# Rescheduling a recurrent loop: softmax steps by readiness, compact column sums, one vector pass for two units, attention moved by four transfers

### What does this kernel compute?

```python
Pn = rmsnorm(P, input_norm_w)
k_proj = Pn @ Wk.T
v_proj = Pn @ Wv.T
for _ in range(3):
    sn = rmsnorm(slots, slot_norm_w)
    q_proj = sn @ Wq.T
    scores = jnp.einsum('bkd,bmd->bkm', q_proj, k_proj) * SCALE
    attn = jax.nn.softmax(scores, axis=-2)
    attn = attn / (jnp.sum(attn, axis=-1, keepdims=True) + EPS)
    updates = jnp.einsum('bkm,bmd->bkd', attn, v_proj)
    slots = gru_cell(updates, slots, gru_wih, gru_whh, gru_bih, gru_bhh)
...
x = x + jnp.tanh(g_xattn[0]) * slots
x = x + jnp.tanh(g_ffn[0]) * mixture_of_experts(layernorm(x))   # 16 experts and a shared one, untouched by the change
```

### Which lines change?

The mathematics stays; placement and some forms are changed.

- VectorE's blend of old and new slots (three operations per unit of 128x512) is done once for a group's two units (128x1024), and both units' `z` gates are kept until then in one of two buffers.
- The column sums no longer come from two float32 matmuls of 512 columns that spread the sums over all rows. Eight float32 matmuls, with 128-column blocks of the exponentials as weights and a two-column moving operand, give 16 sums per row. Epsilon and reciprocal act on 128x16 numbers, which are split into a high and a low part, turned by TensorE, and spread by two float32r matmuls. Token norms are spread in the same way.
- The softmax steps stand elsewhere in the order: the norms are turned right after the scores, the column sums stand inside unit (2,0), both halves of the attention are finished in groups 2 and 3 of the same half.
- ScalarE squares the new slots instead of GpSimd. Attention's high and low parts are written to dead buffers (`rms_c`, `expo`) on all 128 rows, and four DMAs of 128 KB per attention half, in place of two, put both parts in place.

The diff, cut to its core ("..." also stands for removed lines that are shown in the kernel above):

```diff
+        pick_group = asb("pick_group", [P, 2, P], F32R)
+        batch_mask = asb("batch_mask", [P, 2])
...
-            tz = lsb("tz", [P, KC, GROUP])
+            tz = lsb("tz", [P, 2, KC, GROUP])
             hb = lsb("hb", [P, KC, GROUP])
             nn = lsb("nn", [P, KC, GROUP])
             pre = lsb("pre", [P, GROUP])
-            dif = lsb("dif", [P, GROUP])
+            dif = lsb("dif", [P, KC, GROUP])
...
-            csum_c = lsb("csum_c", [P, 2, GROUP])
             attn = lsb("attn", [P, PAIRS, 2, 2 * GROUP], F32R)
-            attn_lo = lsb("attn_lo", [P, GROUP], F32R)
...
+            spread = lsb("spread", [P, BLK, P], F32R)
+            rsum = lsb("rsum", [P, 2])
+            ms = lsb("ms", [P, NB])
+            rms = lsb("rms", [P, NB])
+            rms_t = lsb("rms_t", [P, NB])
+            csum_e = lsb("csum_e", [P, NB])
+            rec = lsb("rec", [P, NB])
+            rms_parts = lsb("rms_parts", [P, P])
+            rec_parts = lsb("rec_parts", [P, P])
...
-                def move_low(s, pair, h):
+                def move_attention(s, pair, h):
+                    half = slice(h * GROUP, (h + 1) * GROUP)
                     sp.wait_ge(v_alo, 2 * s + h + 1)
                     for b in range(2):
-                        sp.dma_start(attn[rows_of(1 - b), pair, b, h * GROUP:(h + 1) * GROUP].bitcast(F32),
-                                     attn_lo[rows_of(b), :].bitcast(F32)).then_inc(d_alo, 16)
+                        sp.dma_start(attn[rows_of(b), pair, b, half].bitcast(F32), rms_c[rows_of(b), h, :]).then_inc(d_attn[h], 16)
+                        sp.dma_start(attn[rows_of(1 - b), pair, b, half].bitcast(F32), expo[rows_of(b), half]).then_inc(d_attn[h], 16)
...
-                        pe.wait_ge(a_attn, 4 * it + 2 * pair + g4 % 2 + 1)
-                        pe.wait_ge(d_alo, 32 * (4 * it + 2 * pair + g4 % 2 + 1))
+                        pe.wait_ge(d_attn[g4 % 2], DMA_ATTN * (2 * it + pair + 1))
...
-                    nc.tensor.transpose(rms_b[0:GPP * BLK, 0:P], rms[:, :], ident[:, :]).then_inc(m_rmst, 1)
+                    nc.tensor.transpose(rms_b[:, 0:P], rms_parts[:, :], ident[:, :]).then_inc(m_rmst, 1)
...
                 def column_sums(s):
                     pe.wait_ge(v_rsum, s + 1)
+                    for c in range(2 * BLK):
+                        last = nc.tensor.matmul(csum_t.rearrange("p (b c) -> p b c", b=2)[:, :, c],
+                                                expo[:, c * P:(c + 1) * P], rsum[:, :], start=True, stop=True)
+                    last.then_inc(m_csum, 1)
+                def turn_rec(s):
+                    pe.wait_ge(v_recd, s + 1)
+                    nc.tensor.transpose(rms_b[:, 0:P], rec_parts[:, :], ident[:, :]).then_inc(m_rect, 1)
+                def spread_rec(s):
+                    pe.wait_ge(v_dia2, s + 1)
                     for h in range(2):
-                        nc.tensor.matmul(score[:, h, :], rsum[:, :], expo[:, h * GROUP:(h + 1) * GROUP],
-                                         start=True, stop=True).then_inc(m_csum, 1)
+                        nc.tensor.matmul(score[:, h, :], pick_group[:, h, :], spread[:, :, :].rearrange("p b t -> p (b t)"),
+                                         start=True, stop=True).then_inc(m_rec, 1)
                 def half_iteration(it, pair, softmax, more):
...
                     gru_unit(it, pair, 0, 0)
                     gru_unit(it, pair, 0, 1)
                     if softmax:
                         sum_squares(pe, first_run - 1, 1 - pair, GPP - 1, (v_ms, s))
                         scores(s, 1 - pair, first_run - GPP)
-                    gru_unit(it, pair, 1, 0, (lambda: turn_rms(s)) if softmax else None)
-                    if softmax:
-                        spread_rms(s, 0)
-                    gru_unit(it, pair, 1, 1)
+                        turn_rms(s)
+                    gru_unit(it, pair, 1, 0, (lambda: spread_rms(s, 0)) if softmax else None)
                     if softmax:
                         spread_rms(s, 1)
+                    gru_unit(it, pair, 1, 1)
                     if more:
                         sum_squares(pe, first_run, pair, 0, (v_ms, s + 1))
-                    gru_unit(it, pair, 2, 0)
-                    gru_unit(it, pair, 2, 1)
+                    gru_unit(it, pair, 2, 0, (lambda: column_sums(s)) if softmax else None)
                     if softmax:
-                        column_sums(s)
+                        turn_rec(s)
+                    gru_unit(it, pair, 2, 1, (lambda: spread_rec(s)) if softmax else None)
                     if more:
                         sum_squares(pe, first_run + 1, pair, 1, (v_ms, s + 1))
                     gru_unit(it, pair, 3, 0)
...
-                def gru_unit(it, pair, g4, c, meanwhile=None):
+                def gru_unit(it, pair, g4, c, scales=None, meanwhile=(), after=()):
                     u = it * UNITS + (pair * GPP + g4) * 2 + c
                     act.wait_ge(v_q, u + 2)
...
                     nc.scalar.activation(tr[:, c, :], gate_r[:, :], ACT.Tanh, bias=half_b_rz[:, c:c + 1],
                                          scale=0.5).then_inc(a_r, 1)
                     act.wait_ge(m_z, u + 1)
-                    nc.scalar.activation(tz[:, c, :], gate_z[:, :], ACT.Tanh, bias=half_b_rz[:, 2 + c:3 + c],
+                    nc.scalar.activation(tz[:, g4 % 2, c, :], gate_z[:, :], ACT.Tanh, bias=half_b_rz[:, 2 + c:3 + c],
                                          scale=0.5).then_inc(a_z, 1)
+                    if scales is not None:
+                        scales()
                     act.wait_ge(m_h, u + 1)
                     nc.scalar.activation(hb[:, c, :], gate_h[:, :], ACT.Identity, bias=half_b_hn[:, c:c + 1],
                                          scale=0.5).then_inc(a_h, 1)
-                    if meanwhile is not None:
-                        meanwhile()
+                    for step in meanwhile:
+                        step()
                     act.wait_ge(v_pre, u + 2)
                     nc.scalar.activation(nn[:, c, :], pre[:, :], ACT.Tanh, bias=b_xn[:, c:c + 1]).then_inc(a_n, 1)
+                    for step in after:
+                        step()
                 def slots_high(it, pair, g4):
-                    act.wait_ge(v_new, it * UNITS + (pair * GPP + g4) * 2 + 3)
+                    act.wait_ge(v_new, it * G + pair * GPP + g4 + 2)
                     sl = tokens(pair, g4)
                     nc.scalar.activation(slots_hi[:, :, sl], slots[:, :, sl], ACT.Copy).then_inc(s_hi, 1)
...
-                def copy_csum(s):
...
+                def attention_hi(s, h):
                     act.wait_ge(v_attn, 2 * s + h + 1)
-                    half = slice(h * GROUP, (h + 1) * GROUP)
-                    for b in range(2):
-                        last = nc.scalar.activation(attn[rows_of(b), pair, b, half], expo[rows_of(b), half], ACT.Copy)
-                    last.then_inc(a_attn, 1)
+                    nc.scalar.activation(rms_c[:, h, :].bitcast(F32R), expo[:, h * GROUP:(h + 1) * GROUP],
+                                         ACT.Copy).then_inc(a_attn, 1)
                 def half_iteration(it, pair, softmax, more=True):
                     s = 2 * it + pair + 1
-                    def high(p, g4):
...
+                    def high(g4):
+                        return (lambda: slots_high(it, pair, g4),) if more else ()
+                    def square(g4):
+                        return (lambda: squares(it, pair, g4),) if more else ()
+                    def last_high():
+                        if pair == 0:
                             act.wait_ge(s_lo, (it + 1) * G - 1)
                             slots_high(it - 1, 1, GPP - 1)
-                        gru_unit(it, pair, 0, 0, last_high)
+                        else:
+                            slots_high(it, 0, GPP - 1)
+                    def last_squares():
+                        if pair == 0:
+                            squares(it - 1, 1, GPP - 1)
+                        else:
+                            squares(it, 0, GPP - 1)
+                    gru_unit(it, pair, 0, 0, None, (last_high, last_squares) if softmax else ())
+                    gru_unit(it, pair, 0, 1)
+                    if softmax:
+                        gru_unit(it, pair, 1, 0, lambda: copy_rms(s, 0), high(0), (lambda: copy_rms(s, 1), *square(0)))
+                        gru_unit(it, pair, 1, 1, None, (lambda: exponentials(s),))
                     else:
-                        gru_unit(it, pair, 0, 0, high(0, GPP - 1))
...
+                        gru_unit(it, pair, 1, 0, None, high(0), square(0))
+                        gru_unit(it, pair, 1, 1)
+                    gru_unit(it, pair, 2, 0, None, high(1), square(1))
+                    gru_unit(it, pair, 2, 1, None, tuple((lambda h=h: attention_hi(s, h)) for h in range(2)) if softmax else ())
```

(120 more changed lines are left out.)

140 lines of the change are left out of this document (38 added, 102 removed).

### What does the profiler show before the change?

One profiled execution on the slowest core, in us unless ns is written; L12 is line 12 of the kernel. 1 busy time (PEld: TensorE's weight loads), 2 busy tenths in 40 slices (PEclk: granted clock), 3 DMA queues, 4 the chain that ended last, 5 costly groups with the idle time before them and its releaser, 6 DMA issues. The chain is left out here.

```text
span 1265.4 us, 18034 instructions
## 1 busy us (share of the span) xinstructions
PE 1140.1 (90%) x6000; PEld 952.3 (75%) x6000; DVE 880.7 (70%) x1618; ACT 567.6 (45%) x834; POOL 414.0 (33%) x319
## 2 busy tenths in 40 slices
PE   5659989898999864799997999999999999999995
PEld 3447767676777654688886888888888888888884
DVE  7586787878788669677894566666666666666652
ACT  4244545454545426423223544545454455454441
POOL 4242333333310024234353143334332343332331
PEclk9659999999999986899998999999999999999998
DMA  4200000000000034400014444444444444444421
GB/s 153 89 9 9 1 17 1 17 0 17 0 17 9 9 118 133 125 17 33 17 34 150 154 118 125 129 134 112 106 125 126 134 134 114 103 129 120 134 35 17
DMA packets 45603, 95.58 MB, mean 76 GB/s; under 512 B 11008, under 2 KB 36864, under 8 KB 41216
## 3 DMA queue, kind: packets, MB, share of 16 engines
q1 hardware_dynamic: 31808, 75.98, 18.1%
q0 software_dynamic: 12288, 17.31, 8.2%
q10 hardware_dynamic: 1472, 1.84, 0.4%
HBM read 74.11 MB, written 17.07 MB: 72 GB/s over the span
## 5 line engine op out<-in xcount | busy, mean ns | idle before, releaser
L1921 DVE SCALAR_TENSOR_TENSOR ehid<-eup,b_up,esilu 128x512 f32<-128x512 f32 x128 | 96.1, 751 | 180.9 <-PE eup L1790 164.7
L1758 POOL DMA_INDIRECT out_tokens<-yo,idx_out x64 | 114.9, 1796 | 240.5 <-DVE yo L1895 225.9
L1844 ACT ACTIVATE esilu<-egate,b_gate 128x512 f32<-128x512 f32 x128 | 87.7, 685 | 156.6 <-PE egate L1790 153.5
L1803 PE MATMUL edown<-w_hi,eh_hi 128*128 128x256 f32 x512 | 145.3, 284 | 0.0
L1803 PE MATMUL edown<-w_hi,eh_lo 128*128 128x256 f32 x512 | 144.3, 282 | 0.0
L1803 PE MATMUL edown<-w_lo,eh_hi 128*128 128x256 f32 x512 | 143.0, 279 | 0.0
L1853 ACT ACTIVATE eh_hi<-ehid 128x512 fp32r<-128x512 f32 x128 | 81.1, 633 | 114.9 <-DVE ehid L1921 114.9
L1873 DVE TENSOR_TENSOR w_lo<-raw,w_hi 128x768 fp32r<-128x768 f32 x128 | 121.2, 949 | 2.0 <-ACT w_hi L1833 2.0
L522 PE MATMUL gate_banks<-slots_hi,whh_hi 128*128 128x512 f32 x288 | 117.4, 408 | 4.6 <-ACT tr L660 4.5
L522 PE MATMUL gate_banks<-slots_hi,whh_lo 128*128 128x512 f32 x288 | 114.7, 398 | 0.0
L522 PE MATMUL gate_banks<-slots_lo,whh_hi 128*128 128x512 f32 x288 | 114.6, 398 | 0.0
(11 more groups left out here) (287 smaller groups left out, 2698.9 us busy)
## 6 DMA issues: line engine op xcount, KB each, us to landing
raw<-in_w_expert SPq DMA_DIRECT2D x32, 1536.0 KB
token_rows<-work SPq DMA_DIRECT2D x8, 512.0 KB, 3.2
out_tokens<-y SPq DMA_DIRECT2D x8, 512.0 KB, 3.0
attn<-attn_lo SPq DMA_DIRECT2D x24, 128.0 KB, 2.3
work<-in_x SPq DMA_DIRECT2D x4, 512.0 KB, 4.8
raw<-in_x SPq DMA_DIRECT2D x4, 512.0 KB, 6.7
b_down<-in_down_b SPq DMA_DIRECT2D x1, 2048.0 KB, 9.2
raw<-in_w_shared SPq DMA_DIRECT2D x1, 1536.0 KB, 11.3
```

Of the source, the lines that this page charges most:

```text
L1758: pool.indirect_dma_start(out, bass.IndirectOffsetOnAxis(idx_out[:, j:j + 1], 0), yo[:, j, :], None, compute_op=ALU.add).then_inc(g_add, 16)
L1803: last = nc.tensor.matmul(edown[:, j // 2, (j % 2) * D:(j % 2 + 1) * D], h[:, f % RING, tok], w[:, f, 4 * P:6 * P], start=(f == 0 and m == ...
L1844: nc.scalar.activation(esilu[:, f % 2, :], egate[:, f % 2, :], ACT.Silu, bias=b_gate[:, bass.ds(e, 1), f:f + 1].rearrange("p a b -> p (a b ...
L1921: nc.vector.scalar_tensor_tensor(ehid[:, f % 2, :], eup[:, f % 2, :], b_up[:, bass.ds(e, 1), f:f + 1].rearrange("p a b -> p (a b)"), esilu ...
```

### What were the times without the change?

| | before |
|---|---|
| time, median of 3 runs | 1268.45 us (1265.12 to 1269.66) |
| the profiled execution's own time | 1267.16 us |
| its span in the profile | 1265.4 us |
| busy PE / PEld (weight load) / DVE / ACT / POOL, share of the span | 90% / 75% / 70% / 45% / 33% |
| loop's matmuls (first to last, about) | 95 to 445 us of the span |
| PE busy in the stretches 160 to 200 and 200 to 240 us | 35.8 and 38.7 of 40 us |
| DVE busy in the same stretches | 32.5 and 35.6 of 40 us |
| granted TensorE clock there | 1.00 (full) |

### What did the forecast say?

TensorE was taken as the loop's limit, to be won by its idle time and extra work. Waits -14, its own work -5, new waits +7, the rest -3 gave -15 us: 1253 us, range 1238 to 1267.

### Did it help?

Run time went down by 2.5%.

| | before | after |
|---|---|---|
| time, median | 1266.78 us (4 runs) | 1234.76 us (4 runs) |
| ratio after to before | | 0.9746 (95% interval 0.9719 to 0.9773) |
| span of the profiled execution | 1265.4 us | 1231.2 us |
| first gate matmul to the first matmul behind the loop | 92.9 to 462.7: 369.8 us | 91.9 to 427.7: 335.9 us |
| busy PE / DVE / POOL, us over the span | 1140.1 / 880.7 / 414.0 | 1123.8 / 806.3 / 378.3 |

The kernel became 32 us faster, twice the 15 us forecast. 34.0 us of the profile's 34.2 us lie in the loop. All executions told here were fast ones but one of 2264 us, of the kernel before with three parts of the change, which its ratio leaves out. The loop of the kernel before ended at about 457 us, and not at the 445 us that the table ahead of the prediction has: with softmax a half took about 64 us there.

The account below looks back on a forecast made before the run.

Parts of the forecast that it names:

- The waits for the attention's DMA and for the norms go, 14 us: In the loop, TensorE waits 7.7 us for the attention's low part and 7.1 us for norms; about 14 us go.
- Spreading the norms saves 8 us: TensorE's matmuls spreading the norms fall from 1.05 us to about 0.25 each; over ten, 8 us come back.
- The column sums cost 3 us of TensorE: Column sums go from 1.8 us to about 2.4 us with turn and spreads; 3 us lost over five halves.
- New waits of 7 us, since TensorE wants to turn the compact reciprocal before VectorE has it: Right after unit (2,0), TensorE waits for the reciprocal behind VectorE's two-unit blend: 1.5 us per half, 7 us in all.
- Only two kinds of wait, for the attention's DMA and for the norms, are TensorE's idle time: TensorE's idle time counted in the loop: 7.7 us for the attention's low part by DMA, 7.1 us for token norms.
- 4 us less ahead of the loop, 1 us more for preparation and the last blend: Dropping the 1.73 us reciprocals saves 4 us ahead of the loop; more preparation and the longer last blend cost about 1.
- The way to slower that was named: VectorE reaches the longer blend late, holding TensorE up some 2.5 us in each of 24 groups: about 1290 us.

### Why was the prediction wrong?

It had the direction and the limit right: TensorE bounds the loop, and the kernel became faster. Its sum of -15 us was half of what came, 1253 us against 1234.76 us, outside its range.

The main cause of the gain is that TensorE hardly waits in the loop any more: its waits there fell from 24.1 to 1.9 us, and its gate matmuls with the small gaps between them from 279.1 to 271.9 us, together 29 of the loop's 34 us. The waits went because VectorE's results came in time at the seam, where one half of the loop's work passes into the next: it began the token norms 8.75 us after TensorE's sums of squares before, and 2.45 us after. For the reciprocals it was shown that their place decides and not VectorE's load: with reciprocals of the old size, 6.9 us per half, put back around the last group of a half, about where the old kernel had them, the changed kernel took 1253.13 us, and with the same reciprocals in stretches where VectorE waits, 1234.21 us. The attention's second half finished at the seam cost 6 to 7 us (1240.87 us), and the blend done per unit 8 us (1242.87 us).

Point by point:

- *The waits for the attention's DMA and for the norms go, 14 us.* Right: 14.8 us by the profile, none left.
- *Spreading the norms saves 8 us.* Right in TensorE's time, 10.5 to 2.3 us over the loop. As a share of the gain it is less: with the spreads read as float32 again the changed kernel took 1238.85 us and its loop 3.8 us more.
- *The column sums cost 3 us of TensorE.* Right: 8.6 to 11.3 us.
- *New waits of 7 us, since TensorE wants to turn the compact reciprocal before VectorE has it.* The step that failed most on the cost side: 1.3 us were measured. 1.5 us per half had been put down because the chain stands behind VectorE's blend of two units. It does, but the blend ended soon enough: the chain of four small operations took 0.9 us and ended 0.3 us after TensorE was ready for it.
- *Only two kinds of wait, for the attention's DMA and for the norms, are TensorE's idle time.* The step that failed most on the gain side. Three more kinds stood in the same view of the trace and were put at nothing, without a reason: 4.5 us for the first tanh of the last half, where ScalarE first had to wait for the late attention, 2.5 us for pre-activations and 2.2 us for row sums; besides these, the gate matmuls took 7.1 us more than in the new kernel, in gaps too short for a row of their own and, for about 1.6 us, in a stretch behind the wait for the tanh where TensorE's granted clock was 0.50. All but 0.6 us of the three kinds went.
- *4 us less ahead of the loop, 1 us more for preparation and the last blend.* Too much: the first gate matmul came 1.05 us earlier, and the wait behind the last one grew by 1.6 us. TensorE began to turn the first slots at 73.3 us in place of 74.6 us: the column sums with their turn and spread stand ahead of it now.

In sum: 7 us expected as new waits came as 1.3 (5.7 us off), and 16.4 us of old waits and gaps were not counted, of which 15.8 went (against these 21.5 us stand 4.4 us by which the stretches ahead of and behind the loop came out worse than reckoned). The loop's end was also misread by 12 us (445 for 457 us), and a half with softmax took 64 us where 61 us were read; no term of the sum rests on it.

The way to slower that was named, VectorE reaching every longer blend late, did not come: the pass over two units took 3.7 us where the two single ones took 4.1 us and more, and it mostly kept clear of GpSimd.

What single parts gave in the old kernel: moving the squares to ScalarE did nothing (1266.61 us against 1265.85 us), moving the norms ahead made it slower (1269.02 us), and cutting the reciprocals to 16 of 256 columns, which leaves the attention unnormalised, gave 10 us; these three together gave 5 us. The first two took one wait away and met the next late thing at the same seam, so TensorE's waits fell by only 7.5 and 2.0 us of 24.1. And in both, TensorE was granted half its clock in some 21 us of the loop in place of 7.2 us, and its gate matmuls took 4.3 and 3.6 us more. The changed kernel leaves almost no wait, and beyond the loop's first 3.4 us no half clock until its last gate matmul.

Undone one at a time in the new kernel, the parts cost 18 (reciprocals in the last group; about 10 us of it waits, 7 us longer gate matmuls), 8, 6 to 7 and 4 us. These shares depend on what stands beside them: the reciprocals alone are worth 0, 10 or 18 us by their place. So no single split of the 32 us is right. Left open, as not tried, are the share of ScalarE's squares and that of the norms' place in the new order, and why some waits of 1.6 to 2.8 us have a stretch at half clock behind them and others have none.

### What carries over to other kernels?

When one engine bounds a pipelined loop, add up all its waits in the loop, the single ones and the short gaps too, and look for the one late engine behind them; where several waits sit at one seam, taking one away moves the time little until the whole chain ahead of the seam is in time. A helper engine's work costs by its place: put what nobody needs at once where that engine waits, and keep the stretch ahead of the recurrence's first dependent step free. A reckoning of new waits has to be made with the timeline of the new order and not with a round figure per half. And a small change is read with the granted clock beside it: a wait saved and a stretch at half clock gained look like no change at all.

### What did the runs show of the hardware?

VectorE operations were held for as long as GpSimd ran. In the kernel before, a 128x16 step of the norms that takes 0.17 us lasted 1.77 us when it began 0.15 us after a GpSimd multiplication of 128x1024 (1.90 us), and a 128x512 operation of 0.69 us lasted 2.39 us beside another. With the squares on ScalarE the same steps of the norms took 0.17 us each. The Trainium skill, page "SBUF — State Buffer", section "Who interferes with whom", says that a VectorE instruction with two SBUF inputs, or one in a two-port mode, and a GpSimd instruction that reads SBUF take a shared port pair in turns, and that the later one is blocked for the whole of the other. The traces agree for operations with two SBUF inputs, and those with one operand in PSUM kept their 0.69 us. The 128x16 step that was held has one SBUF input; that it ran in a two-port mode is what the page would make of it, and no run here shows it.

TensorE's granted clock fell to half inside the loop in short stretches. Shortly ahead of each, TensorE had waited, or gone through its matmuls of one or two columns, or both. It was 0.50 from 417.5 to 420.9 us in the kernel before, behind a wait of 4.5 us, and from 156.5 to 159.9 us in the changed kernel with reciprocals of the old size around the last group of a half, behind one of 2.2 us; with the squares on ScalarE in the old order two of four waits of 1.6 us were followed by such a stretch. Eight waits of 1.6 to 1.9 us in the kernel before, for norms and for DMA, were not. Two stretches, at 315.8 us with the squares on ScalarE and at 251.6 us with the blend per unit, had such small matmuls and no wait over 0.8 us ahead of them. A gate matmul at half clock took 0.43 us from start to start.

A float32 matmul of 16 rows by 512 columns took 1.05 us from start to start, a float32r one of 128 rows 0.23 us, at the full granted clock in both.
